# One pipeline step of a fused token, delta-rule and expert kernel, its operations put in another order

### What is the reference?

```python
h = einsum('bg,egp->bep', x, weight * mask) + bias
h = h + attn(layernorm(h))
h = h + experts(layernorm(h))

def attn(x):                       # delta rule over the 16 tokens of a sample, 8 heads of 64
    out = x @ ip_w.T + ip_b
    out = fast_ff(out, layer 0); out = ffn(out); return fast_ff(out, layer 1)

def delta_rule(q, k, v, beta):     # q, k softmaxed, beta a sigmoid
    step: W += (beta * (v - W k)) k^T;  out = W q

def experts(q_tok):                # 8 heads, top 8 of 128 x 128 pairs each: 64 rows for a token
    indices, best_s = top pairs of the product keys
    x = gelu(einsum('nd,nhkd->nhk', q_tok, w_down_embed[indices]))
    return einsum('nhk,nhkd->nd', x * softmax(best_s), w_up_embed[indices])
```

### What does the change do?

The calls in `step` are put in another order on PE, ScalarE and VectorE. On VectorE, dots of a part stand between operations of other tiles; `cube` and `gate` of chunk 2 go from the end of the step in which the tile is `c` to the next step, where it is `d`; `add_first` goes from the end of a step to the start of the next; `add_right` is called for each half. On PE, `up` of parts 4 and 5 stand later among the solves. VectorE's waits for its own results no longer go by one counter for each tile's line of work but by a semaphore for each kind of operation, waited on where the result is used; `xd`, `g1` to `g4` and `th` grow from 16 to 64 columns, so chunks no longer share them. Two steps of the same function take the place of the written-out tail. Every operation keeps its shape and its count. The diff, cut to the orders and the helpers whose waits move:

```diff
@@ -428,77 +444,86 @@
 
             def step(f, m, t, c, d):
 
-
                 if t is not None:
                     move_slabs(t, 1)
                 if d is not None:
-                    diagonals(d, 3)
+                    gelu(d, 2)
+                if f is not None:
+                    move_norm(f, 0)
+                if m is not None:
+                    move_norm(m, 2)
+                    relu(m)
+                if f is not None:
+                    move_norm(f, 1)
+                if d is not None:
                     diagonals(d, 4)
-                if m is not None:
-                    move_norm(m, 2)
-                if f is not None:
-                    move_norm(f, 0)
-                if m is not None:
-                    relu(m)
+                if f is not None:
+                    beta(f, 0)
                 if d is not None:
                     diagonals(d, 5)
-                if f is not None:
-                    move_norm(f, 1)
-                if f is not None:
-                    beta(f, 0)
-                if t is not None:
-                    move(t, 1, P_Y, y, 1, D)
+                if t is not None:
+                    move_first(t, 1, 0)
+                    move_first(t, 1, 1)
+                if d is not None:
+                    gelu(d, 3)
                 if f is not None:
                     exps(f, 0, 0)
+                if t is not None:
+                    move_last(t, 1, 0)
+                    move_last(t, 1, 1)
+                if f is not None:
                     exps(f, 0, 1)
                 if t is not None:
-                    move(t, 1, P_Z, z, 1, D)
                     move_out(t, 1)
                 if f is not None:
                     move_keys(f, 0)
-                    move_rest(f, 0)
-                if d is not None:
-                    gelu(d, 3)
-                if f is not None:
+                if d is not None:
+                    diagonals(d, 6)
+                if f is not None:
+                    move_scaled(f, 0)
+                    move_queries(f, 0)
                     move_slabs(f, 0)
                 if t is not None:
                     move_norm(t, 4)
+                if d is not None:
+                    diagonals(d, 7)
+                if c is not None:
+                    gelu(c, 0)
                 if m is not None:
                     move_norm(m, 3)
-                if d is not None:
-                    diagonals(d, 6)
+                if c is not None:
+                    gelu(c, 1)
                 if t is not None:
                     product_queries(t)
-                if d is not None:
-                    diagonals(d, 7)
-                if c is not None:
-                    gelu(c, 0)
+                if c is not None:
                     diagonals(c, 0)
-                if c is not None:
...
-            def dot(line, t, m):
-
-                c = m * SP // CS
+                weight_line.settle()
+
+            def dot(t, m):
+
+                if m == 0:
+                    dve.wait_ge(query_ready, t + 1)
+                else:
+                    dve.wait_ge(dotted, at(t, SLOTS, SP * m))
                 dve.wait_ge(got[m], at(t, 16 * SP, 16 * SP))
                 for k in range(SP):
                     s = SP * m + k
-                    line.did(v.scalar_tensor_tensor(prod[:, k, :], rows_got[:, s, 0:P], 1.0, q_now[:, :], ALU.mult,
-                                                    ALU.mult, accum_out=xd[:, s - CS * c:s - CS * c + 1]))
+                    v.scalar_tensor_tensor(prod[:, k, :], rows_got[:, s, 0:P], 1.0, q_now[:, :], ALU.mult,
+                                           ALU.mult, accum_out=xd[:, s:s + 1]).then_inc(dotted, 1)
+
+            def cube(t, c, cols=slice(0, CS)):
+
+                line = cube_line
+                line.start(t, CUBES * c)
+                slots = slice(CS * c + cols.start, CS * c + cols.stop)
+                dve.wait_ge(dotted, at(t, SLOTS, slots.stop))
+                line.did(v.tensor_tensor(g1[:, slots], xd[:, slots], xd[:, slots], ALU.mult))
                 line.settle()
-
-            def cube(line, c, cols=slice(0, CS)):
-
-                line.did(v.tensor_tensor(g1[:, cols], xd[:, cols], xd[:, cols], ALU.mult))
+                line.did(v.tensor_scalar(g2[:, slots], g1[:, slots], 0.044715, 1.0, ALU.mult, ALU.add))
                 line.settle()
-                line.did(v.tensor_scalar(g2[:, cols], g1[:, cols], 0.044715, 1.0, ALU.mult, ALU.add))
+                v.tensor_tensor(g3[:, slots], g2[:, slots], xd[:, slots], ALU.mult).then_inc(u_ready, 1)
+
+            def gate(t, c, cols=slice(0, CS), n=None):
+
+                line = gate_line
+                line.start(t, c)
+                dve.wait_ge(th_ready, at(t, CHUNKS, (n or c) + 1))
+                slots = slice(CS * c + cols.start, CS * c + cols.stop)
+                line.did(v.scalar_tensor_tensor(g4[:, slots], th[:, slots], 1.0, xd[:, slots], ALU.add, ALU.mult))
                 line.settle()
-                v.tensor_tensor(g3[:, cols], g2[:, cols], xd[:, cols], ALU.mult).then_inc(u_ready, 1)
-
-            def gate(line, t, c, cols=slice(0, CS), n=None):
-
-                dve.wait_ge(th_ready, at(t, CHUNKS, (n or c) + 1))
-                line.did(v.scalar_tensor_tensor(g4[:, cols], th[:, cols], 1.0, xd[:, cols], ALU.add, ALU.mult))
-                line.settle()
-                slots = slice(CS * c + cols.start, CS * c + cols.stop)
-                v.tensor_tensor(val[:, slots], g4[:, cols], w_now[:, slots], ALU.mult).then_inc(val_ready, 1)
+                v.tensor_tensor(val[:, slots], g4[:, slots], w_now[:, slots], ALU.mult).then_inc(val_ready, 1)
 
...
-            def hand_over_query():
-
-                experts.did(v.tensor_copy(q_now[:, :], normed_s))
-                experts.settle()
+            def hand_over_query(t):
+
+                if not isinstance(t, int) or t > 0:
+                    dve.wait_ge(dotted, at(t, SLOTS, 0))
+                v.tensor_copy(q_now[:, :], normed_s).then_inc(query_ready, 1)
 
             def add_second(t):
 
+                dve.wait_ge(res_ready, t + 1)
                 dve.wait_ge(att_ready[1], at(t, 1, 1))
                 v.tensor_tensor(tile_of(t), res[:, :], bank(5, 0, P), ALU.add).then_inc(block_added, 1)
...
+            def norm_start(f, m):
+                if m is not None:
+                    dve.wait_ge(att_used, m + 1)
+                    hold()
+                layer_norms((m, 2, lambda: xs_m), (f, 0, lambda: tile_of(f)))
+
+            def norm_first(f):
+                dve.wait_ge(xs_ready, f + 1)
+                hold()
+                layer_norms((f, 1, lambda: xs[:, :]))
+
+            def norm_second(m, t):
+                if m is not None:
+                    dve.wait_ge(fed, m + 1)
+                if t is not None:
+                    dve.wait_ge(block_added, t + 1)
+                hold()
+                layer_norms((m, 3, lambda: xs_m), (t, 4, lambda: tile_of(t)))
...
             def step(f, m, t, c, d):
 
-
-                for line, tile in ((first, f), (middle, m), (second, t), (chosen, t), (experts, c), (late, d)):
-                    if tile is not None:
-                        line.start(tile)
-                layer_norms((middle, 2, xs_m) if m is not None else None,
-                            (first, 0, tile_of(f)) if f is not None else None)
-                if t is not None:
-                    move_outs(t, 1, halves=(0,))
-                    pick_near(second, t, 1)
+                if t is not None:
+                    residual(t)
+                if d is not None:
+                    dot(d, 6)
+                if m is not None:
+                    add_first(m)
+                if d is not None:
+                    cube(d, 2)
+                if f is not None or m is not None:
+                    norm_start(f, m)
+                if t is not None:
+                    pick_near(t, 1)
+                    move_outs(t, 1, 0)
+                if d is not None:
+                    gate(d, 2)
+                if t is not None:
                     move_far(t, 1)
-                    move_outs(t, 1, halves=(1,))
-                    substitute(second, t, 1)
+                if f is not None:
+                    project(f)
+                if m is not None:
+                    add_bias(m)
+                if f is not None:
+                    norm_first(f)
+                if m is not None:
+                    end_feed(m)
+                if d is not None:
+                    dot(d, 7)
+                    cube(d, 3)
+                if t is not None:
+                    substitute(t, 1, 0)
+                    substitute(t, 1, 1)
                     spread_inverse(t, 1)
-                if m is not None:
-                    middle.did(v.tensor_tensor(xs_b, xs_m, rows_sb[:, P:2 * P], ALU.add))
-                    middle.settle()
-                if f is not None:
```

(286 more changed lines are left out.)

321 lines of the change are left out of this document (149 added, 172 removed).

### What does the profiler show before the change?

The page is one execution under the profiler, slowest core; times in us unless marked ns, Lnnn a source line. Parts: engine busy times, 40 slices in busy tenths (PEclk is TensorE's granted clock), DMA queues, the critical chain, the costliest instruction groups (busy, mean ns, idle before and its releaser), DMA issues.

```text
span 1426.1 us, 14308 instructions
## 1 busy us (share of the span) xinstructions
PE 753.6 (53%) x3864; PEld 576.4 (40%) x3864; DVE 666.4 (47%) x3064; ACT 385.9 (27%) x1444; POOL 493.2 (35%) x524
## 2 busy tenths in 40 slices
PE   4775567772057546645664655464655353441305
PEld 1111456662046435634563545353635242441304
DVE  4786435581038534554355436643654173235114
ACT  0000224420033324223331423142414034130305
POOL 0000000017700453444344444434343544627570
PEclk9998657866567677657665768575858575665657
DMA  9996200003300221222122221212121212313230
GB/s 352 373 373 238 82 1 0 1 22 104 104 7 1 59 72 47 61 60 62 57 61 59 60 59 55 58 55 71 43 59 54 83 54 66 90 35 97 75 107 17
DMA packets 55450, 118.86 MB, mean 83 GB/s; under 512 B 9040, under 2 KB 38104, under 8 KB 55000
## 3 DMA queue, kind: packets, MB, share of 16 engines
q0 software_dynamic: 24576, 67.14, 16.4%
q1 hardware_dynamic: 29976, 46.38, 9.3%
q10 hardware_dynamic: 832, 4.64, 0.8%
HBM read 117.07 MB, written 1.05 MB: 83 GB/s over the span
## 4 chain that ended last, share of the span: by engine, by line
another core or an unknown queue 27%; DVE 24%; PE 22%; issue 11%; ACT 9%; DMA 7%; DVEq 0%; SPq 0%; PEldq 0%; ACTq 0%; PEld 0%
DMA ring<-weight 6%; PE ps L1047 5%; DVE mask_mem L777 4%; PE ps L1144 4%; ACT mask_mem L426 3%; ACT eqk L360 3%; PE ps L1106 2%; DVE besti L716 2%; PE ps L1021 2%; DVE ring L569 1%; DVE rs L609 1%; DVE best L713 1%; PE ps L1041 1%; PE ps L1009 1%
## 5 line engine op out<-in xcount | busy, mean ns | idle before, releaser
L310 POOL DMA_INDIRECT ring<-table,idx_now x512 | 490.7, 958 | 458.9 <-PE ps L1144 280.6
L1144 PE MATMUL ps<-ring,mask_mem 128*128 128x128 f32 x1024 | 167.0, 320 | 200.3 <-ACT mask_mem L426 156.9
L1144 PEld LDWEIGHTS ps<-ring,mask_mem 128*128 128x128 f32 x1024 | 152.2, 230 | 213.3 <-ACT mask_mem L426 104.4
L426 ACT ACTIVATE mask_mem<-fc_sb,val 128x128 f32<-128x128 f32 x512 | 155.1, 394 | 15.1 <-DVE val L795 9.0
L302 POOL COPY idx_now<-idx_all 128x64 uint32 (+1 forms) x8 | 2.3, 291 | 441.5 <-DVE idx_all L756 441.5
L1047 PE MATMUL ps<-rhs_v,t8t 128*128 128x64 f32 x512 | 95.7, 365 | 71.3 <-issue 47.8
L1047 PEld LDWEIGHTS ps<-rhs_v,t8t 128*128 128x128 f32 x512 | 92.1, 276 | 87.2 <-issue 60.0
L777 DVE SCALAR_TENSOR_TENSOR mask_mem<-ring,q_now 128x128 f32<-128x128 f32 x512 | 115.5, 286 | 20.7 <-issue 13.5
L569 DVE TENSOR_TENSOR ring<-ring,mask_mem 128x1024 f32<-128x1024 f32 x78 | 90.9, 1220 | 25.3 <-DMA ring<-weight 25.3
L986 PE MATMUL ps<-ring,x_mem 128*64 128x512 f32 x312 | 87.8, 660 | 25.8 <-DVE ring L569 23.5
L383 ACT ACTIVATE y<-ps 128x256 f32<-128x256 f32 x64 | 23.5, 397 | 234.8 <-remote 137.2
(11 more groups left out here) (131 smaller groups left out, 1227.9 us busy)
## 6 DMA issues: line engine op xcount, KB each, us to landing
ring<-weight SPq DMA_DIRECT2D x26, 1536.0 KB, 12.2
ring<-table,idx_now POOLq DMA_INDIRECT x512
mats<-packed ACTq DMA_DIRECT2D x1, 2820.0 KB, 9.3
mask_mem<-mask SPq DMA_DIRECT2D x1, 2496.0 KB
x_mem<-x_t SPq DMA_DIRECT2D x1, 1248.0 KB
mats<-packed ACTq DMA_DIRECT2D x1, 845.0 KB, 7.3
fc_sb<-fconst ACTq DMA_DIRECT2D x1, 672.0 KB, 7.0
h_dram<-h_cols SPq DMA_DIRECT2D x2, 256.0 KB, 3.2
```

What stands on the lines that cost most here:

```text
L310: pool.indirect_dma_start(out=rows_got[:, s, :], out_offset=None, in_=table, in_offset=bass.IndirectOffsetOnAxis(ap=idx_now[:, n, s:s + 1] ...
L426: last = nc.scalar.activation(diag[:, m % 2, k, :], ident, ACT.Copy, scale=val[:, s:s + 1])
L1144: last = mm(bank(UP, 0, P), diag[:, m % 2, k, :], rows_got[:, s, P:2 * P], start=(s == 0), stop=(s == SLOTS - 1))
```

### What were the times without the change?

| | |
|---|---|
| time, median of 3 runs | 1440.62 us (1430.67 to 1441.18) |
| profiled execution: time | 1427.89 us |
| profiled execution: span | 1426.1 us |
| PE busy | 753.6 us, 53% |
| VectorE busy | 666.4 us, 47% |
| ScalarE busy | 385.9 us, 27% |
| POOL busy | 493.2 us, 35% |
| granted TensorE clock, mean | 0.696 of full speed |

### What was expected?

No engine's work was taken to fill a 146.70 us turn; waits and gathers fill the rest. 1440.6 us less 40 (26 in four loop turns, some 14 in eight fill and drain steps) made about 1400 us, range 1335 to 1455 us.

### What happened to the run time?

The kernel now needs 8.0% less time.

| | before | after |
|---|---|---|
| time, median of 10 runs | 1433.04 us (1426.04 to 1441.18) | 1320.03 us (1314.34 to 1323.22) |
| ratio, 95% interval | | 0.9197 (0.9169 to 0.9225) |
| profiled execution: time, span | 1427.89, 1426.1 us | 1326.95, 1325.1 us |
| PE, VectorE, ScalarE busy | 753.6, 666.4, 385.9 us | 752.4, 661.7, 380.2 us |
| granted TensorE clock, mean | 0.696 | 0.718 |

The kernel is 113 us faster, 8%. The engines' work is nearly the same; the idle time shrank. Two things of the description further up need mending. The token weights do not take 390 us: in the trace of the kernel before, PE's last product with them starts at 132.7 us, and the pipeline follows.

What follows compares the result with a forecast made beforehand.

Steps and rivals of the forecast that it cites:

- The standstills: Four stretches of a loop turn, 52.65 us together, no engine named; taken as the gathers' cost, most of it kept.
- the 23.4 us of VectorE's idle time a turn outside the standstills: Short VectorE waits for PE and ScalarE at `add_first`, `add_right` and `add_second`; claimed as where the change can win.
- A quarter to a third of it: Share of VectorE's 23.4 us claimed filled by other tiles' work: 6 to 7 us a turn, 26 us in four turns.
- The steps around the loop: Eight steps that fill and drain the pipeline; claimed to gain half as much again as the loop turns, some 14 us.
- Waits moved to the use: VectorE's waits for its own results; claimed to save almost nothing, since every operation stays.
- The other side: Later second chunk of gathers hits another busy stretch: 7 us more a turn, about 1475 us; slower by over 1%: 0.22.

### Why the direction was right and the size wrong

The prediction was 1400 us, in 1335 to 1455 us; the kernel takes 1320.03 us, faster than the range.

The main cause of the 113 us: VectorE stands idle less for answers of PE and ScalarE. Its work is the same, 70 us in a turn of the loop; its idle time in a turn fell from 76.1 to about 65 us. Work of other tiles is ready in its queue at places where it waited, and PE and ScalarE give some answers earlier; no run parts these two. That the order does this by itself is shown with the gathers replaced by stores that cost POOL almost nothing: the new order still leads by 104.3 us (876.4 against 980.7 us), and in two turns at the same granted clock of 0.87 VectorE's waits fall from 17.3 to 6.0 us, 11.3 of the 13.4 us by which the turn is shorter. In the kernel with gathers a part of the gain comes another way: moving the `cube`, tanh and `gate` of chunk two, with `up` of parts 4 and 5, gained 42 us in the kernel before and lost 12 us without gathers. The traces point to the waits that fall into the gathers: in one turn of each trace, its three longest waits, 12.5 to 14.7 us, became one of 15.3 us and shorter ones. Why answers come so late in those stretches stays open.

- *The standstills (stretches of 11 to 15 us for which the profile names no cause on this core) go with the gathers, and most of them stays.* Right for the price: with the gathers taken away the kernel before fell from 1433.96 to 980.7 us, and the gathers cost 453 us in the old order and 444 us in the new, 54 and 55 us in a turn. For the stretches themselves it was too strong: those pieces of the chain that ended last came to 190 us in four turns before and 120 us after. (The four pieces that I added to 52.65 us for one turn lie in two; single turns have 40.2 to 53.4 us.)
- *The gain lies in the 23.4 us of VectorE's idle time a turn outside the standstills.* The size of that idle time was right: without gathers VectorE idled 22.5 us a turn in the old order and 10.8 us in the new. The places were not: I named the waits at `add_first`, `add_right` and `add_second`, which came to 3.3 of the 17.3 us of waits without gathers; the longest, 6.4 us, were at the two maxima. And with gathers the gain does not lie only there: chunk two's move gained 42 us with gathers only.
- *A quarter to a third of it is filled, 6 to 7 us a turn, 26 us in four turns.* This is one of the two terms that were mis-sized. The share came from no row. VectorE's idle time fell by 11 us a turn, about half of 23.4 us, and the four turns gave 50.2 us.
- *The steps around the loop give half as much again, 14 us.* This is the other term, and the larger miss: 25.5 us ahead of the four turns and 25.3 us behind them, 50.8 us, as much as the turns themselves. Ahead, 14.9 us were won before the first gather was issued. Behind, most goes with the gathers: without them the new order gains 9.4 us there.
- *Waits moved to the use save almost nothing.* Right: with the waits put back, in addition to those at the use, the kernel took 1318.53 us.
- *The other side: with `up` of part 5 and the chunk-2 gate later, a chunk of gathers falls upon another busy stretch.* It did not come: with only part 5 of `up` late the kernel before took 1423.88 us, 0.6% less, and the whole move, `gate` and part 4 with it, was the one that brought 42 us.

What each part is worth depends on the rest. Undone one at a time in the new order, chunk two's `cube`, tanh and `gate` cost 47.8 us (part of which may be a tanh that then stands last in ScalarE's queue), the dots of parts 0 to 3 24.8 us, the second layer's projections 12.3 us and the waits nothing; such figures need not add up to the whole. The like totals with and without gathers also hide a shift: chunk two's move gives 42 us with gathers and -12 us without, so the other moves give 1389.56 - 1320.03 = 70 us with and 992.7 - 876.4 = 116 us without. The sums for the right sides, `add_first`, the new tail, and what the parts do together were not taken apart.

### What carries over to other kernels?

When several engines walk through a software pipeline in fixed orders, add up the waits of the busiest engine over a whole turn, one line for each, and put ready work of another tile ahead of each of them; do not stop at the longest. Do not discount the steps that fill and drain the pipeline: here eight of them gave as much as four turns of the loop (50.8 and 50.2 us). An operation whose answer another engine needs belongs ahead of bulk work in its queue, above all shortly before a stretch in which answers come late: 3 us of `up` ahead of `feed_out` went with a wait of 14.7 us on VectorE, and of 2.25 us where they stood behind it (read from two traces; no run moved them alone). Waits that were already met cost nothing: 1318.53 us with them and 1320.03 us without. Test a move in the place where it will stand: chunk two's gave 42 us with gathers and cost 12 us without.

### What did the runs show of the hardware?

In a stretch of indirect gathers PE, ScalarE and VectorE stand idle together, though POOL alone issues them. Timeline of the kernel after around the end of such a stretch (POOL's first gather starts at 708.56 us, its last at 727.54 us):

```profile
722.38 0.29 DVE L812 SCALAR_TENSOR_TENSOR mask_mem<-ring,q_now 128x128 f32<-128x128 f32 x1
...
723.42 0.29 DVE L812 SCALAR_TENSOR_TENSOR mask_mem<-ring,q_now 128x128 f32<-128x128 f32 x1 [0.74 <-issue]
...
725.52 0.29 DVE L812 SCALAR_TENSOR_TENSOR mask_mem<-ring,q_now 128x128 f32<-128x128 f32 x1 [1.29 <-issue]
...
731.18 0.60 ACT L413 ACTIVATE x_mem<-ps 128x512 f32<-128x512 f32 x1 [16.01 <-remote]
```

The eight dots of one part start 0.21 us apart up to the sixth, at 722.38 us; ahead of the last two VectorE idles 0.74 and 1.29 us and waits for nothing shown. ScalarE's copy of the outputs comes after 16.0 idle us, 2.7 us after the last gather is issued; PE's product that it copies had ended at 714.3 us. Taking the gathers away took 453 us from the kernel before, and the mean granted clock rose from 0.696 to 0.813 of full speed.

The Trainium skill's page "SBUF — State Buffer" (section "Who interferes with whom") states that DMA never contends with a compute engine. For the ports of the memory this may hold; the measured time says that here the kernel still loses 453 / 32 = 14 us for each of the 32 stretches of some 20 us, the lower clock included, and the measurement decides. What that is was not shown: late answers between engines and late instructions would both look like this. The page "Runtime: NRT & Kernel Launch" of the Trainium skill (section "Instruction fetch mechanics") states that each engine's instructions are refilled in blocks of 16 KiB through a DMA queue; the page of the profile lists such packets (queue 8: 20 packets, 0.33 MB, so 16 KB each), but no run here tells whether they come late.
